# Down projection of a gated feed-forward layer: TensorE waits for weight differences piece by piece, and VectorE's list there is reordered

## The diff under test

TensorE no longer waits once for all pieces of product 3 and once for all pieces of product 4 in the first pair: it waits in front of every second matmul for the one piece that is read next. VectorE's list `WD_SUMS` gives the new order of the pieces: the five pieces 3 that need no late load, then the pieces 1 and 7 of index 4, the sum of `h_act` for product 1, then the pieces 3, 1 and 7 of index 5 and the six pieces 4. Waits between pieces name the single piece that has to be done. The layernorm of plain tile 0 is split: its statistics stay ahead of the first pair's corrections, the rest (`ln3_rest`) comes between the first and the second correction. On ScalarE, in the first turn of the loop over pairs, the copies of the next pair's products 3, 4 and 1 come earlier, ahead of the writes of tiles 2 and 3. The arithmetic is the same.

```diff
--- before.py
+++ after.py
@@ -77,7 +77,15 @@
 
 C_INNER = 16
 
-V_B3 = HALF // 2 * 2 + 8
+
+WD_SUMS = ([(6, i) for i in range(6)]
+           + [(m, i) for i in range(4) for m in (1, 7)]
+           + [(3, i) for i in range(5)] + [(1, 4), (7, 4)]
+           + [(3, 5), (1, 5), (7, 5)] + [(4, i) for i in range(6)])
+
+
+def wd_sum_done(m, i):
+    return WD_SUMS.index((m, i)) + 1
 
 
 def dproduct_done(r, m):
@@ -844,16 +852,13 @@
 
 
                         if r == 0:
-                            pe.wait_ge(v_b, V_B3)
                             pe.wait_ge(a_sl, 4 * N_STEP)
                             pe.wait_ge(v_hs, 2 * N_STEP)
                             pe.wait_ge(l_h, 2 * N_STEP)
                         else:
                             pe.wait_ge(v_o, 2 * r - 1)
                     elif m == 4:
-                        if r == 0:
-                            pe.wait_ge(v_b, 5 * HALF // 2)
-                        else:
+                        if r > 0:
                             pe.wait_ge(v_o, 2 * r)
                     elif m == 1:
                         pe.wait_ge(*h_sum_done(r, 1))
@@ -873,6 +878,9 @@
                     dst = dbank(r, {1: "Z", 7: "Z", 3: "X", 5: "X", 4: "Y",
                                     2: "Y", 6: "W"}[m])
                     for c in range(HALF):
+                        if r == 0 and m in (3, 4) and c % 2 == 0:
+
+                            pe.wait_ge(v_b, wd_sum_done(m, c // 2))
 
                         if m in (3, 4, 1):
                             mm = pe.matmul(dst, ho[:, c, :], wd_operand(m, c),
@@ -1069,14 +1077,22 @@
             for r in range(N_DPAIR):
                 a, b = NPLAIN + 2 * r, NPLAIN + 2 * r + 1
                 ln_sqrt(a)
+                if r == 0:
+
+                    copy_3(1)
                 ln_out(a)
                 ln_sqrt(b)
-                if r + 1 < N_DPAIR:
+                if r == 0:
+                    copy_4(1)
+                    copy_1(1)
+                    ln_out(b)
+                elif r + 1 < N_DPAIR:
                     copy_3(r + 1)
-                ln_out(b)
-                if r + 1 < N_DPAIR:
+                    ln_out(b)
                     copy_4(r + 1)
                     copy_1(r + 1)
+                else:
+                    ln_out(b)
             s.wait_ge(a_out, NQ)
             s.dma_start(out=out_t[NQ - 1][:, 0:512], in_=ob[0][:, 0:512]
                         ).then_inc(d_out[0], 16)
@@ -1482,14 +1498,14 @@
                 if n == 3:
 
                     v.wait_ge(p_k0, 1)
-                    v.wait_ge(v_b, V_B3 - HALF // 2)
+                    v.wait_ge(v_b, wd_sum_done(6, i))
                 if n == 4:
 
                     if HALF + 2 * i < C_INNER:
                         v.wait_ge(p_k0, 1)
                     else:
                         v.wait_ge(p_dn, 2 * NPLAIN - 1)
-                    v.wait_ge(v_b, 4 * HALF // 2)
+                    v.wait_ge(v_b, wd_sum_done(7, i))
                 rows = slice(2 * i, 2 * i + 2)
                 out, in0, in1, alu = {
                     6: (wds[6][:, rows, :], b11, b12, ALU.add),
@@ -1520,7 +1536,7 @@
                 v.tensor_tensor(out=h_operand(r, m), in0=in0, in1=in1, op=alu
                                 ).then_inc(v_as, 1)
 
-            def ln3(t, waits):
+            def ln3_stats(t, waits):
 
                 par = t % 2
                 slot = t % 4
@@ -1538,6 +1554,10 @@
                                      in0=mv4[:, 2 * par:2 * par + 1],
                                      scalar1=-1.0, scalar2=None,
                                      op0=ALU.mult))
+
+            def ln3_rest(t):
+                par = t % 2
+                slot = t % 4
                 v.wait_ge(a_sd4, t + 1)
                 mark(v.reciprocal(out=r4[:, par:par + 1],
                                   in_=sd4[:, par:par + 1]))
@@ -1560,33 +1580,32 @@
                                        op0=ALU.mult, op1=ALU.add
                                        ).then_inc(v_o, 1)
 
-            def ln3_plain(t):
-                ln3(t, ((p_dn, 2 * t + 1, 0), (p_dn, 2 * t + 2, 1)))
+            def ln3(t, waits):
+                ln3_stats(t, waits)
+                ln3_rest(t)
+
+            def plain_halves(t):
+                return (p_dn, 2 * t + 1, 0), (p_dn, 2 * t + 2, 1)
 
 
             v.wait_ge(p_m, len(PRODUCTS))
             v.wait_ge(l_h, 2 * N_STEP)
             v.wait_ge(v_hs, 2 * N_STEP)
-            for i in range(HALF // 2):
-                wd_sum(6, i)
-            for i in range(4):
-                wd_sum(1, i)
-                wd_sum(7, i)
-            for i in range(HALF // 2):
-                wd_sum(3, i)
-            for i in range(4, HALF // 2):
-                wd_sum(1, i)
-                wd_sum(7, i)
-            for i in range(HALF // 2):
-                wd_sum(4, i)
-            for m in (1, 5, 2, 7, 6):
+            for m, i in WD_SUMS:
+                if (m, i) == (3, 5):
+
+                    h_sum(0, 1)
+                wd_sum(m, i)
+            for m in (5, 2, 7, 6):
                 h_sum(0, m)
-            ln3_plain(0)
+            ln3_stats(0, plain_halves(0))
             for r in range(N_DPAIR):
                 a, b = NPLAIN + 2 * r, NPLAIN + 2 * r + 1
 
                 for n, (m, c_out, add, acc) in enumerate(
                         ((5, c_3, "X", "Z"), (2, c_4, "Y", "W"))):
+                    if r == 0 and n == 1:
+                        ln3_rest(0)
                     v.wait_ge(l_de, r + 1)
                     v.wait_ge(p_d, dproduct_done(r, m))
                     mark(v.tensor_tensor(out=c_out[:], in0=c_4[:],
@@ -1599,7 +1618,7 @@
                                     ).then_inc(v_f, 1)
                 if r == 0:
 
-                    ln3_plain(1)
+                    ln3(1, plain_halves(1))
                 if r + 1 < N_DPAIR:
                     h_sum(r + 1, 1)
                 ln3(a, ((p_d, dproduct_done(r, 5), 1),
```

## What the kernel has to compute

```
x = x + layernorm(attn(layernorm(x)))
y = layernorm(x)
gate = y @ wg.T ;  up = y @ wu.T
h = silu(gate) * up                  # 2048 x 3072 per core
x = x + layernorm(h @ wd.T)          # the change is in this line
```

## The kernel as it stood

| | before |
|---|---|
| time, median of 3 (lowest to highest) | 1091.69 us (1090.85 to 1095.93) |
| the profiled execution's own time, and its span | 1090.91 us, 1089.4 us (core 6, the slowest; cores 1085.7 to 1089.4) |
| TensorE (PE) busy | 1063.7 us, 98% |
| VectorE (DVE) busy | 648.5 us, 60% |
| ScalarE (ACT) busy | 316.7 us, 29% |
| GpSimd (POOL) busy | 275.6 us, 25% |
| chain that ended last, by engine | PE 87%, DVE 4%, DMA 4%, issue 2% |

### Its profile

How to read it: one execution, slowest core, us unless ns; L and a number is a source line. 1 busy time by engine, 2 the same in 40 slices (tenths; PEclk the granted TensorE clock), 3 DMA queues, 4 the chain that set the end, 5 groups by cost and what they waited for, 6 DMA issues and landing times.

```text
span 1089.4 us, 16402 instructions; the slowest of 8 cores (1085.7 to 1089.4 us)
## 1 busy us (share of the span) xinstructions
PE 1063.7 (98%) x4988; PEld 484.1 (44%) x4988; DVE 648.5 (60%) x1398; ACT 316.7 (29%) x565; POOL 275.6 (25%) x244
## 2 busy tenths in 40 slices
PE   5999999999999999999999999999999999999996
PEld 3444444444444444444444444444444444344443
DVE  6267434335555555555555677666666665776876
ACT  4534343222222222222222223333333333022222
POOL 4000000101111111111111204565655566025250
PEclk9999999999999999999999999999999999999998
DMA  9969989823345444444444573373443236733333
GB/s 211 215 150 209 182 151 183 171 39 88 88 88 87 88 88 87 88 88 88 88 88 87 96 127 40 40 97 40 54 53 50 40 39 83 131 115 118 117 117 116
DMA packets 173349, 112.23 MB, mean 103 GB/s; under 512 B 146512, under 2 KB 150608, under 8 KB 173264
## 3 DMA queue, kind: packets, MB, share of 16 engines
q1 hardware_dynamic: 151680, 64.77, 28.8%
q0 software_dynamic: 20288, 41.95, 22.3%
q10 hardware_dynamic: 1296, 4.46, 1.3%
HBM read 83.89 MB, written 16.78 MB: 92 GB/s over the span
## 4 chain that ended last, share of the span: by engine, by line
PE 87%; DVE 4%; DMA 4%; issue 2%; POOL 1%; ACT 1%; DVEq 0%; ACTq 0%; POOLq 0%
PE ps L701 20%; PE ps L807 20%; PE ps L720 19%; PE ps L684 13%; PE ps L882 6%; PE ps L878 4%; PE ps L803 3%; DMA wdT<-wdT 2%; PE ps L671 1%; DMA wspT_sb<-wspT 1%; DMA xs<-x 1%; DVE st L1530 0%; DVE h_act L1340 0%; POOL wspT_sb L479 0%; POOL wdT L518 0%
## 5 line engine op out<-in xcount | busy, mean ns | idle before, releaser
L701 PE MATMUL ps<-s_FM,eT 128*128 128x512 bf16 x1024 | 223.6, 379 | 0.0
L720 PE MATMUL ps<-s_tok,pT 128*128 128x512 bf16 x1024 | 223.5, 379 | 0.0
L720 PEld LDWEIGHTS ps<-s_tok,pT 128*128 128x128 bf16 x1024 | 100.3, 98 | 120.7
L701 PEld LDWEIGHTS ps<-s_FM,eT 128*128 128x128 bf16 x1024 | 100.1, 98 | 120.9
L966 ACT ACTIVATE S_sb<-S_sb,nmx 128x1024 bf16<-128x1024 f32 x64 | 72.7, 1136 | 213.2 <-DVE nmx L1256 213.2
L1247 DVE TENSOR_SCALAR_CACHE_REDUCE S_sb<-ps 128x1024 f32<-128x1024 f32 x64 | 78.2, 1223 | 55.7 <-PE ps L701 52.0
L684 PE MATMUL ps<-xnT,wspT_sb 128*128 128x512 bf16 x448 | 97.2, 379 | 0.0
L1448 DVE TENSOR_TENSOR tmp<-tmp,ps 128x512 f32<-128x512 f32 x88 | 56.6, 684 | 57.9 <-POOL tmp L572 46.1
L807 PE MATMUL ps<-u_x,wraw 128*128 128x512 bf16 x352 | 90.0, 379 | 0.0
L807 PE MATMUL ps<-xn2T,wsum 128*128 128x512 bf16 x352 | 79.6, 379 | 0.0
L572 POOL TENSOR_TENSOR tmp<-tmp,tmp 128x512 f32<-128x512 f32 x44 | 62.5, 1447 | 50.7 <-ACT tmp L1006 50.7
(11 more groups left out here) (137 smaller groups left out, 1314.6 us busy)
## 6 DMA issues: line engine op xcount, KB each, us to landing
xs<-x SPq DMA_DIRECT2D x24, 512.0 KB, 6.2
xr<-x POOLq DMA_DIRECT2D x16, 512.0 KB, 6.3
x_sc<-xr POOLq DMA_DIRECT2D x16, 512.0 KB, 3.0
x1b<-x_sc SPq DMA_DIRECT2D x16, 512.0 KB, 3.9
out<-ob SPq DMA_DIRECT2D x15, 512.0 KB, 3.9
wraw<-wg POOLq DMA_DIRECT2D x24, 256.0 KB, 7.9
wraw<-wu POOLq DMA_DIRECT2D x24, 256.0 KB, 8.6
wdT<-wdT POOLq DMA_DIRECT2D x12, 512.0 KB, 11.1
```

The source lines that it names most:

```text
L701: mm = pe.matmul(bank(2 * slot + half), e_t[:, j, cols], s_FM[:, j, m0:m0 + 512], start=(j == 0), stop=(j == KC - 1))
L720: mm = pe.matmul(bank(pv_bank(t) + nb), pT[:, m, :], s_tok[:, m, nb * 512:(nb + 1) * 512], start=(m == 0), stop=(m == NT - 1))
```

## Forecast, written ahead of the run

TensorE was taken as the bound almost everywhere. Core 6 should win about 4.5 us and cores without a lowered clock 2 to 3, so the time falls by about 4 us to 1087.7 us, between 1085.4 and 1091.0.

## On the chip

New time over old: 0.9965, so close to no change.

| | after | before, from the section on its profile |
|---|---|---|
| time, median | 1088.17 us | 1091.69 us |
| ratio after to before | 0.9965, 95% interval 0.9955 to 0.9975 | |
| the profiled execution, its slowest core | 1088.30 us, core 2, 1086.7 us | 1090.91 us, core 6, 1089.4 us |
| spans of the cores | 1084.2 to 1086.7 us | 1085.7 to 1089.4 us |

The interval of the ratio is a gain of 0.25 to 0.45%, some 3 to 5 us. The page of the kernel after, slowest core 2, hardly shows it: the busy times of whole engines move by 0.1 to 3.3 us against the page before, which is of another core.

What follows compares the result with a forecast made beforehand.

Steps and rivals of the forecast that it cites:

- stops between products 3 and 4 of the first pair: TensorE, first pair: the 2.67 us idle before product 4, waiting for all six pieces of its operand, should go.
- a core with a lowered clock: Core 6, granted clock 0.72 behind the pause: should win about 4.5 us, 1.7 us of the pause's price being the clock.
- the cores at full clock: Cores without a lowered clock, such as core 2, win only their pause: 2 to 3 us.
- another core becomes the slowest: Once core 6 wins about 4.5 us, another core is slowest, so the time falls by about 4 us.
- the waits of the second pair: TensorE, second pair: waits of 0.31 and 0.39 us, expected to shrink at most by half.
- The feared way: First pair: second correction, behind about 1.9 us of layernorm, holds product 6 and lowers the clock: about 1093 us; slower, 0.03.

## Afterwards

### Why the prediction was right

The prediction was 1087.7 us with a range of 1085.4 to 1091.0, and the chance of 0.78 on a change within 0.5%; the kernel took 1088.17 us, ratio 0.9965.

- **Main cause: TensorE no longer stops between products 3 and 4 of the first pair.** On core 6 that stop was 2.67 us, and the twelve matmuls behind it took 4.44 us at a granted clock of 0.72 where they take 2.75 us at 1.00, another 1.69 us. Four of the eight cores had such a fall of the clock, the other four only a stop of 1.59 to 2.67 us. Stop and fall are gone on all eight after the change. With a stop of 2.28 to 2.68 us put back into the changed kernel and all else kept, the ratio was 1.0006 (0.9996 to 1.0015): the whole gain went.
- **The sum by cores.** For core 6: 2.67 + 1.69, plus 0.70 for two waits of the second pair that went, plus 0.60 for a wait on a weight load that this execution did not have, less 0.99 for a new wait, is 4.7 us; its span fell by 4.3 us (1089.4 to 1085.1). For core 3, whose stop was 1.59 us at full clock: 1.59 + 0.70 - 0.99 is 1.3, and its span fell by 1.5 us (1085.7 to 1084.2). The prediction gave a core with a lowered clock 4.5 us and the cores at full clock 2 to 3. The same sum gives 2.3 and 2.4 us for the two of these with stops of 2.55 and 2.67 us, but 1.3 and 1.7 us for the two with stops of 1.59 and 1.97 us. That another core becomes the slowest, and the time falls by less than core 6 wins, came true: core 2, at 1086.7 us. It began its first pair at 949.64 us, the last of the eight, so what sets the time there is in part when the work ahead of the pair is done, which the change does not touch.
- **Luck in the total.** At least 0.35 us more than the prediction allowed was won in the second pair, and 0.99 us that its sum did not have was lost before product 6. The two partly cancel, and for core 6 the 0.60 us of the load that happened not to be waited for closed the rest. The mechanism was right; that the time came within 0.5 us of the forecast is in part luck.
- **List and piecewise waits are needed together for the whole gain.** The new list with one wait for a whole product still stopped 1.41 to 1.76 us and gave 0.9984 (0.9975 to 0.9993), a part of the gain. The piecewise waits with the old list gave 1.0011 (1.0002 to 1.0019), nothing, for a reason told below. Both together, with the layernorm and ScalarE as before, gave 0.9961 (0.9947 to 0.9974), level with the whole change. So splitting the layernorm and moving ScalarE's copies were not shown to win anything here: in the trace they exchange 0.7 us of waits in the second pair for 0.99 us before product 6.
- **A term that was mis-sized: the waits of the second pair.** The prediction let the waits of 0.31 and 0.39 us, before products 2 and 7 of the second pair, shrink by at most half; they vanished. With the layernorm's split and ScalarE's new order undone, waits of 0.34 to 0.92 us were back there on every core.
- **The feared way came, smaller than feared.** The prediction named the rest of the layernorm, put ahead of the second correction, as what could hold product 6, and gave it about 1.9 us and a lowered clock. It holds product 6 by 0.99 us on all cores, and the clock stays at 1.00. Its cause was not in the prediction, and it is not the length of the layernorm's rest: a VectorE operation on 128x1 numbers started while GpSimd added two 128x1536 tensors, and ended only when GpSimd did, after 1.41 instead of 0.22 us. Written with one tensor and two scalars it took 0.27 us at the same place, and the wait fell under 0.2 us on all cores with the rest of the layernorm where it was (ratio 0.9959, 0.9945 to 0.9972; the difference to 0.9965 is within the intervals).
- **Why the piecewise waits alone gave nothing.** They moved TensorE ahead, and with it GpSimd's sum, which TensorE releases. Before, the small operation began 1.5 us ahead of that sum; now it began 0.1 us after it: it took 2.97 us, the layernorm stood ahead of the first correction, and product 7 waited 3.58 us, on seven of eight cores with a lowered clock behind it. With the one-tensor form this kernel went from 1.0011 to 0.9978 (0.9968 to 0.9988), and the wait to 0.87 us. So this collision ate the gain. The old list costs less: what it still costs against the new one is not shown in time, since 0.9978 and 0.9961 have intervals that overlap, but waits of 0.46 to 0.87 us before product 7 of the first pair and 0.34 to 0.57 us in the second pair stayed.

Left open: why the clock falls on one core and not on another behind stops of the same length, and which of the split and the ScalarE order takes away the waits of the second pair (they were only undone together).

### What to carry to other kernels

When a stop of the bounding engine is removed, everything that it releases moves ahead too: list what else will then run at the same time as the engine that has to deliver next, and expect the stop to reappear there, as it did with 3.58 us. A wait of 2 to 3 us for one operand can be cut by ordering the producer's list by landing and use and waiting piece by piece; the two together paid most here (0.9961, against 0.9984 for the order alone and 1.0011 for the waits alone, 0.9978 once the collision behind them was removed). In a trace, a tiny operation that takes microseconds (1.41 and 2.97 us for 128x1 numbers) is held by something: look for the engine whose instruction ends at the same moment.

### What the runs showed of the hardware

- A VectorE operation with two tensors in SBUF waits until a GpSimd addition that is already running ends, here at two sizes. On 128x1 numbers it took 1.41 us when it started 1.70 us into a GpSimd sum of 3.10 us, 2.97 us when it started 0.12 us into one of 3.08 us, 0.22 us when it ended ahead of it. On 128x1536 numbers, in the second pair of the kernel after (core 2), it took 3.58 us where it takes 0.95 us alone, 0.32 us into a GpSimd sum of 3.08 us; TensorE did not wait for it there:

```profile
983.85 3.58 DVE L1536 TENSOR_TENSOR h_act<-h_act 128x1536 bf16<-128x1536 bf16 x1
```

```profile
983.53 3.08 POOL L611 TENSOR_TENSOR h_act<-h_act 128x1536 bf16<-128x1536 bf16 x1
```

- The Trainium skill states this in "SBUF — State Buffer", section "Who interferes with whom": a VectorE instruction with two SBUF inputs contends with a GpSimd instruction that reads SBUF for the port pair that the two share, which is an exclusive lock, and the order of issue decides which of them blocks. The traces agree, and VectorE operations with at most one tensor in SBUF, a reciprocal of 0.15 us at 959.94 and a correction of a PSUM bank of 0.70 us at 959.33 on core 6, ran at their usual length during the sum that held the small operation.
- With one tensor and two per-partition scalars, all of them in SBUF, the same arithmetic was not held: 0.27 us, 0.13 us into GpSimd's sum.
- Stops of TensorE of 1.41 to 1.76 us left the granted clock at 1.00 on all eight cores, and so did those of 1.59 and 1.97 us in the kernel before. Behind stops of 2.28 to 2.68 us it fell on some cores and not on others (with the pause put back, 2.28 and 2.41 us with a fall, 2.28, 2.67 and 2.68 us without; before, 2.67 us both ways), at a price of 1.5 to 1.7 us for the twelve matmuls behind them; behind stops of 3.58 us it fell on seven cores of eight.
